# ScalarE's queue reordered, fine rows loaded in three parts, and rotated x issued one quarter ahead, in a two-layer CIN kernel

## The chip, the cores and the metric

The kernel runs on one core of one Trainium2 chip. The metric is the time of one execution in device microseconds. Three runs of the kernel before took 1810.71, 1812.01 and 1814.22 us, median 1812.01.

## The reference

The input x has 1024 samples of 64 fields with 32 elements each. Every layer multiplies x's fields with the fields of a hidden tensor, pair by pair, and mixes the products with weights (a compressed interaction network). Layer one pairs x with itself and gives 128 outputs; after the ReLU, 64 of them ("direct") go to the result and 64 ("hidden") are paired with x in layer two. The result is the sum of both over the 32 elements, a 1024 x 128 matrix.

```python
def layer(x0, hidden, W, b, n_fields, h_prev):
    Wr = W.reshape(W.shape[0], n_fields, h_prev)
    z = jnp.einsum('ofh,bef,beh->boe', Wr, x0, hidden) + b[:, None]
    return jax.nn.relu(z)
x0 = jnp.transpose(x, (0, 2, 1))
z1 = layer(x0, x0, W1, b1, 64, 64)               # 128 outputs
direct1, nxt = z1[:, :64, :], z1[:, 64:, :]
z2 = layer(x0, jnp.transpose(nxt, (0, 2, 1)), W2, b2, 64, 64)   # 64 outputs
y = jnp.sum(jnp.concatenate([direct1, z2], axis=1), axis=-1)
```

## The kernel before

**Layout.** x lies in DRAM as 64 fields (written twice, so that a window of 64 rows may wrap) by 32768 columns, a column being one element of one sample. The columns are worked in 32 chunks of 1024. For a chunk, products of pairs of fields are made on 128 partitions: the *fine* rows (x_fine, four tiles of 1024 columns, 2 MB) hold x rotated by 0 to 7 fields, two rotations to a tile, and the *coarse* rows (x_coarse, or h_base and h_coarse for layer two) hold x or hidden rotated by a multiple of 8. One coarse tile times the four fine tiles gives four product tiles. Layer one needs four coarse tiles for a chunk, since pairs with x are symmetric, and layer two eight. The squares of x are a matter of their own: two short matmuls with diagonal weights, for each half.

**Quarters.** The loop of every engine runs over q, a quarter of a chunk: one layer-one group (group1(q)) and two layer-two groups, g = 2q - 10 and 2q - 9, of the chunk before or the one before that (LAG = 10). There are 128 quarters and five more for layer two's rest.

**Who does what in a quarter.**
- VectorE multiplies: the product of quarter q for layer one (L287, 4 x 1024 columns), then the two for layer two (L296; of the odd one only three tiles, as GpSimd makes the fourth). Between them it sums the read results (reduce1 L301, reduce2 L306).
- ScalarE copies each coarse tile into PSUM ahead of VectorE (copy1 L419 for x, copy2 L433 for hidden; two PSUM buffers, so a copy waits until the product two before it is done), rounds the four layer-one product tiles to fp32r (round_high, L440), makes the squares (L408), and reads the sums out of PSUM: hidden (read_hidden, L451), direct (read_direct, L458), layer two (read_z2, L466).
- GpSimd makes what the rounding left over (rest, L231), tile by tile, after each rounding; then the fourth tile of the odd layer-two product (help2, L242).
- TensorE multiplies with the weights: for each layer-one tile and half, high times w_hi, high times w_lo, low times w_hi (L345, 24 matmuls a quarter), waiting for each tile's remainder; then 32 fp32 matmuls of layer two (L358). A chunk begins with the squares (L331), which start a new sum in PSUM and so wait until the direct sums of the chunk before have been read (z1_read).
- SyncE issues nearly all DMAs, in order, one queue: rotated hidden (L192, SBUF to SBUF, HC = 3 buffers), fine rows (L166, FINE = 3 chunks), coarse x (L174, XC = 2 buffers), the result (L200).

**What sets the order.** Each engine's program is written out by hand; an engine works its queue strictly in order, and semaphores join the engines. Pair buffers limit how far VectorE runs ahead: an odd layer-two product waits until TensorE has used the group three before (PAIRS2 = 3), a layer-one product until the one two before is used.

**Where the change touches.** In ScalarE's loop, in the first quarter of a chunk (q % 4 == 0), read_hidden of the chunk before stands ahead of the first rounding, and read_direct ahead of copy1; squares for the next chunk come at the end of the third quarter (q % 4 == 2); read_z2 is at the end of the second quarter (q % 4 == 1). On SyncE, a quarter issues rotated hidden for two groups, in the second quarter the fine rows of the next chunk (two DMAs of 1 MB), and then coarse x of quarter q + 2, two DMAs of 256 KB, once copy1(q) has freed the buffer. The rotated-hidden loads wait among other things for the copy of a group and, for odd groups, for GpSimd's help.

Of the kernel before, what the change touches and what calls it, by code (L numbers as in the profile page):

```python
# [4 lines left out]
B, F, E = 1024, 64, 32  # L5
H1, H2 = 64, 64
O1 = 2 * H1
N = B * E
P = 128
CH = 1024  # L10
HALF = CH // 2
NCH = N // CH
# [5 lines left out]
NA = 4  # L18
L1G = 4
# [3 lines left out]
NQ = NCH * L1G  # L23
# [4 lines left out]
FINE = 3  # L28
# [3 lines left out]
XC = 2  # L32
# [4 lines left out]
def first_g(q):  # L37
    return 2 * q - LAG
# [6 lines left out]
def seq1(q):  # L45
    return q + min(max(first_g(q), 0), NG)


def seq2(g):
    return min((g + LAG) // 2 + 1, NQ) + g  # L50


def is_helped(g):
    return g % 2 == 1 or g > first_g(NQ - 1)


def helped(g):
    return sum(is_helped(k) for k in range(g + 1))


def x_rows(xT, r, c):

    return xT[r:r + F, c * CH:(c + 1) * CH]


def cin_program(nc, xT, w1f, w1r, w1d, w2t, b1, b2, y):
# [7 lines left out]
    with ctx:  # L74
        def sb(name, shape, dtype=fp32):
            return ctx.enter_context(nc.sbuf_tensor(name, shape, dtype))

        def sem(name):
            return ctx.enter_context(nc.semaphore(name))

        x_fine = sb("x_fine", [P, FINE, NA, CH])
# [32 lines left out]
        fine_ready = [sem(f"fine_ready{k}") for k in range(FINE)]  # L114
# [30 lines left out]
        block = ctx.enter_context(nc.Block())  # L145

        def fine_count(c):
            return 32 * (c // FINE + 1) - (32 if c % FINE == 0 else 0)

        def hc_index(g):  # L150
            return (g // L2G) * (L2G - 1) + g % L2G - 1

        @block.sync
        def _(sp):
            def load_fine(c):
                if c >= NCH:
                    return
                if c >= FINE:

                    last = (c - FINE) * L2G + L2G - 1  # L160
                    sp.wait_ge(pairs_made, seq2(last) + 1)
                    sp.wait_ge(helped_made, helped(last))
                    sp.wait_ge(squares_made, 2 * (c - FINE + 1))
                for u in range(2):
                    source = bass.AP(xT.tensor, u * N + c * CH, [[N, F], [2 * N, NA], [1, CH]])
                    sp.dma_start(x_fine[F * u:F * u + F, c % FINE], source).then_inc(fine_ready[c % FINE], 16)  # L166

            def load_coarse(q):
                if q >= NQ:
                    return  # L170
                if q >= XC:
                    sp.wait_ge(copied, seq1(q - XC) + 1)
                for u in range(2):
                    sp.dma_start(x_coarse[F * u:F * u + F, q % XC],  # L174
                                 x_rows(xT, 8 * (q % L1G + 1), q // L1G)).then_inc(xc_ready[q % XC], 16)

            def rotate_hidden(last):

                b = last % L2G
                if b == 0 or last < -3:  # L180
                    return
                g = last + (HC if b + HC < L2G else HC + 1)
                if g >= NG:
                    return
                j = hc_index(g)
                sp.wait_ge(hidden_made, 2 * (g // L2G + 1))
                if last >= 0:
                    sp.wait_ge(copied, seq2(last) + 1)
                    if is_helped(last):
                        sp.wait_ge(helped_made, helped(last))  # L190
                for u in range(2):
                    sp.dma_start(h_coarse[F * u:F * u + F, j % HC],  # L192
                                 h_base[8 * (g % L2G):8 * (g % L2G) + F, :]).then_inc(hc_ready[j % HC], 16)

            y_v = y.rearrange("(g c h b) o -> g h c b o", g=NCH // GRP, c=GRP, h=2)

            def store(g):
                sp.wait_ge(y_copied, g + 1)
                for h in range(2):
                    sp.dma_start(y_v[g, h], y_sb[:, h * O1:h * O1 + O1]).then_inc(y_stored, 16)  # L200

            load_coarse(0)
            for a in range(NA):
                for u in range(2):
                    sp.dma_start(x_fine[F * u:F * u + F, 0, a],
                                 x_rows(xT, 2 * a + u, 0)).then_inc(first_fine[a], 16)
            load_coarse(1)
            load_fine(1)
            load_fine(2)
            for q in range(LAST_Q + 1):  # L210
                rotate_hidden(first_g(q))
                rotate_hidden(first_g(q) - 1)
                if q % L1G == 1 and q >= 9:
                    load_fine((q - 9) // L1G + FINE)
                load_coarse(q + XC)
                if q % (L1G * GRP) == 14 and q > 14:
                    store((q - 14) // (L1G * GRP) - 1)
            store(NCH // GRP - 1)
            sp.wait_ge(y_stored, 16 * 2 * (NCH // GRP))
# [170 lines left out]
        def _(act):  # L390
# [30 lines left out]
            def copy2(g):  # L421
                if not 0 <= g < NG:
                    return
                s = seq2(g)
                if g % L2G == 0:
                    act.wait_ge(hidden_made, 2 * (g // L2G + 1))
                    source = h_base[:]
                else:
                    j = hc_index(g)
                    act.wait_ge(hc_ready[j % HC], 32 * (j // HC + 1))  # L430
                    source = h_coarse[:, j % HC]
                act.wait_ge(pairs_made, s - 1)
                nc.scalar.activation(coarse_ps[:, s % 2], source, ACT.Copy).then_inc(copied, 1)  # L433

            def round_high(q, a):
                t = q * NA + a
                act.wait_ge(pairs_made, seq1(q) + 1)
                if t >= HIGHS:
                    act.wait_ge(tiles1_used, t - HIGHS + 1)
                nc.scalar.activation(high1[:, t % HIGHS], pairs1[:, q % PAIRS1, a], ACT.Copy).then_inc(hi_made, 1)  # L440

            def read_hidden(c):
                act.wait_ge(tiles1_used, (c + 1) * L1G * NA)
                if c > 0:

                    j = hc_index(c * L2G - 1)
                    act.wait_ge(hc_ready[j % HC], 32 * (j // HC + 1))
                    if is_helped((c - 1) * L2G):
                        act.wait_ge(helped_made, helped((c - 1) * L2G))
                for h in range(2):  # L450
                    nc.scalar.activation(h_base[F * h:F * h + F, :], z1[H1:O1].rearrange("p h n -> p (h n)"),  # L451
                                         ACT.Relu, bias=b1_sb[H1:O1, :]).then_inc(hidden_made, 1)

            def read_direct(c):
                if c > 0:
                    act.wait_ge(reduced1, c)
                for h in range(2):
                    rd = nc.scalar.activation(relus[F * h:F * h + F, 0, :], z1[0:H1, h, :], ACT.Relu,  # L458
                                              bias=b1_sb[0:H1, :])
                rd.then_inc(z1_read, 1)  # L460

            def read_z2(c):
                act.wait_ge(pairs2_used, (c + 1) * L2G)
                if c > 0:
                    act.wait_ge(reduced2, c)
                nc.scalar.activation(relus[:, 1, :], z2[:, :], ACT.Relu, bias=b2_sb[:]).then_inc(z2_read, 1)  # L466
# [22 lines left out]
            for q in range(LAST_Q + 1):  # L489
                copy2(first_g(q))  # L490
                if q < L1G:
                    round_w1(q)
                if q % L1G == 0 and 0 < q <= NQ:
                    read_hidden(q // L1G - 1)
                if q < NQ:
                    round_high(q, 0)
                copy2(first_g(q) + 1)
                if q < NQ:
                    round_high(q, 1)
                if q % L1G == 0 and 0 < q <= NQ:  # L500
                    read_direct(q // L1G - 1)
                copy1(q + 1)
                if q < NQ:
                    round_high(q, 2)
                    round_high(q, 3)
                if q % L1G == 2 and q // L1G + 1 < NCH:
                    square(q // L1G + 1)
                if q % L1G == 1 and q >= 9:
                    read_z2((q - 9) // L1G)
                if q % (L1G * GRP) == 12 and q > 12:  # L510
                    copy_out((q - 12) // (L1G * GRP) - 1)
            read_z2(NCH - 1)
# [36 lines left out]
```

## Time and profile before

| What | Value |
|---|---|
| median of three runs | 1812.01 us |
| the profiled execution, its own time | 1814.63 us |
| its span, first to last instruction | 1812.8 us |
| TensorE busy | 1698.7 us (94%) |
| VectorE busy | 1585.7 us (87%) |
| GpSimd busy | 1524.8 us (84%) |
| ScalarE busy | 1058.0 us (58%) |
| DMA moved | 256.69 MB, mean 142 GB/s |
| TensorE's granted clock, mean | 0.992 |

Times are in microseconds from the start of the span. Busy times leave out waiting. In a timeline row stand start, duration, engine, line, operation, what is written and read, sizes and count; the bracket gives the idle time before it and what ended it. A list of waits says which engine and line waited for which other, the total, how often, and the longest. A matmul's end is modelled, so it may show longer than the spacing of two.

### The profile page before, as it was taken

To read this page: it belongs to the slowest core of one execution; us is meant where nothing else is said; L and a number is where in the kernel's file an instruction comes from. 1 tells how busy PE (TensorE), PEld (TensorE's weight loads), DVE (VectorE), ACT (ScalarE), POOL (GpSimd) and SP (SyncE) were. 2 spreads that over 40 slices of the span, in tenths; PEclk is the share of its full clock that TensorE was granted. 3 is DMA by queue.
4 is the path that set the end of the run, shared out by engine and by line. 5 is a ranking of instruction groups with operands and counts; after the bars stand their busy time and mean duration, and the time that the engine had idled before them with its cause. 6 is when DMAs were issued, how large, how long until landed. Compare 5 with 4: busy or idle time off the path is not lost.

```text
span 1812.8 us, 19492 instructions
## 1 busy us (share of the span) xinstructions
PE 1698.7 (94%) x7304; PEld 854.8 (47%) x7304; DVE 1585.7 (87%) x460; ACT 1058.0 (58%) x1129; POOL 1524.8 (84%) x651
## 2 busy tenths in 40 slices
PE   2599999999999999999999999999999999999997
PEld 1345445445445445445454445445445445445442
DVE  3599988999898899898898899998998999898985
ACT  2565656665656665656665656665656665656641
POOL 3789889889889889889889889889889889889883
PEclk9799999999999999999999999999999999999999
DMA  9346665576765576765576665576665576665532
GB/s 228 90 106 158 154 146 130 131 162 149 162 145 129 132 165 143 163 145 129 131 162 142 160 145 132 128 162 147 158 146 129 130 163 149 160 145 130 132 94 52
DMA packets 76767, 256.69 MB, mean 142 GB/s; under 512 B 12928, under 2 KB 14080, under 8 KB 76544
## 3 DMA queue, kind: packets, MB, share of 16 engines
q1 hardware_dynamic: 74912, 252.23, 60.2%
q10 hardware_dynamic: 1760, 3.21, 0.8%
q8 instruction: 57, 0.93, 0.2%
q14 instruction: 38, 0.31, 0.1%
HBM read 137.43 MB, written 0.52 MB: 76 GB/s over the span
## 4 chain that ended last, share of the span: by engine, by line
PE 29%; DMA 23%; POOL 16%; ACT 14%; issue 10%; SPq 5%; DVE 2%; ACTq 1%; DVEq 0%; POOLq 0%
DMA x_coarse<-xT 23%; PE z L358 15%; PE z L345 14%; POOL low L231 12%; ACT high L440 6%; POOL pairs L242 4%; SPq L166 3%; ACT relus L458 2%; ACT h_base L451 2%; SPq L192 2%; ACT coarse_ps L433 2%; ACT coarse_ps L419 2%; SPq L174 1%; DVE pairs L296 1%; DVE pairs L287 1%
## 5 line engine op out<-in xcount | busy, mean ns | idle before, releaser
L231 POOL TENSOR_TENSOR low<-pairs,high 128x1024 fp32r<-128x1024 f32 x512 | 1212.5, 2398 | 254.3 <-ACT high L440 251.9
L296 DVE TENSOR_TENSOR pairs<-x_fine,coarse_ps 128x3072 f32<-128x3072 f32 (+1 forms) x256 | 988.6, 3863 | 166.6 <-PE z L358 115.1
L358 PE MATMUL z<-pairs,w 128*64 128x512 f32 x4096 | 908.4, 596 | 6.5 <-DVE pairs L296 5.7
L440 ACT ACTIVATE high<-pairs 128x1024 fp32r<-128x1024 f32 x512 | 523.7, 1047 | 191.5 <-DVE pairs L287 184.2
L287 DVE TENSOR_TENSOR pairs<-x_fine,coarse_ps 128x4096 f32<-128x4096 f32 x127 | 560.6, 4414 | 23.7 <-ACT coarse_ps L419 23.7
L358 PEld LDWEIGHTS z<-pairs,w 128*64 128x64 f32 x4096 | 283.3, 137 | 567.0 <-issue 555.6
L345 PE MATMUL z<-high,w_hi 128*128 128x512 f32 x1024 | 428.0, 418 | 83.6 <-POOL low L231 83.5
L345 PE MATMUL z<-high,w_lo 128*128 128x512 f32 x1024 | 402.2, 393 | 0.0
L345 PE MATMUL z<-low,w_hi 128*128 128x512 f32 x1024 | 401.0, 392 | 0.0
L242 POOL TENSOR_TENSOR pairs<-x_fine,h_coarse 128x1024 f32<-128x1024 f32 x132 | 318.2, 2411 | 18.8 <-ACT coarse_ps L433 16.2
L345 PEld LDWEIGHTS z<-high,w_hi 128*128 128x128 f32 x1024 | 192.9, 188 | 263.8 <-POOL low L231 117.9
L433 ACT ACTIVATE coarse_ps<-h_coarse 128x1024 f32<-128x1024 f32 x224 | 227.7, 1017 | 98.2 <-DVE pairs L296 61.6
L419 ACT ACTIVATE coarse_ps<-x_coarse 128x1024 f32<-128x1024 f32 x128 | 130.9, 1023 | 210.8 <-DMA x_coarse<-xT 119.7
L345 PEld LDWEIGHTS z<-low,w_hi 128*128 128x128 f32 x1024 | 193.2, 189 | 43.2
L345 PEld LDWEIGHTS z<-high,w_lo 128*128 128x128 f32 x1024 | 193.7, 189 | 31.7
L451 ACT ACTIVATE h_base<-z,b_sb 64x1024 f32<-64x1024 f32 x64 | 71.0, 1110 | 152.4 <-PE z L345 151.6
L466 ACT ACTIVATE relus<-z,b_sb 128x512 f32<-128x512 f32 x32 | 22.1, 689 | 82.7 <-PE z L358 82.7
L331 PE MATMUL z<-squares,diag 64*128 64x512 f32 x128 | 38.0, 672 | 18.7 <-ACT squares L408 12.9
L458 ACT ACTIVATE relus<-z,b_sb 64x512 f32<-64x512 f32 x64 | 43.7, 683 | 1.2
L408 ACT ACTIVATE squares<-x_fine 64x512 f32<-64x512 f32 x64 | 39.9, 623 | 0.8
L433 ACT ACTIVATE coarse_ps<-h_base 128x1024 f32<-128x1024 f32 x32 | 32.3, 1010 | 0.0
L301 DVE TENSOR_REDUCE sums<-relus 128x16 f32<-128x512 f32 x32 | 21.7, 680 | 10.6 <-ACT relus L458 10.6
(18 smaller groups left out, 61.9 us busy)
## 6 DMA issues: line engine op xcount, KB each, us to landing
h_coarse<-h_base SPq DMA_DIRECT2D x448, 256.0 KB, 4.4
x_coarse<-xT SPq DMA_DIRECT2D x256, 256.0 KB, 5.4
x_fine<-xT SPq DMA_DIRECT2D x62, 1024.0 KB, 12.2
x_fine<-xT SPq DMA_DIRECT2D x8, 256.0 KB, 10.3
pairs<-w1f ACTq DMA_DIRECT2D x4, 256.0 KB, 15.7
pairs<-w1r ACTq DMA_DIRECT2D x4, 256.0 KB, 18.4
w<-w2t ACTq DMA_DIRECT2D x1, 1024.0 KB, 31.5
y<-y_sb SPq DMA_DIRECT2D x8, 64.0 KB
```

The source lines that it names most:

```text
L166: sp.dma_start(x_fine[F * u:F * u + F, c % FINE], source).then_inc(fine_ready[c % FINE], 16)
L231: nc.gpsimd.tensor_tensor(low1[:, q % PAIRS1, a], pairs1[:, q % PAIRS1, a], high1[:, t % HIGHS].bitcast(fp32), ALU.subtract).then_inc(lo_m ...
L242: nc.gpsimd.tensor_tensor(pairs2[:, g % PAIRS2, NA - 1], x_fine[:, (g // L2G) % FINE, NA - 1], coarse, ALU.mult).then_inc(helped_made, 1)
L287: nc.vector.tensor_tensor(pairs1[:, q % PAIRS1], x_fine[:, c % FINE], spread(s), ALU.mult).then_inc(pairs_made, 1)
L296: nc.vector.tensor_tensor(pairs2[:, g % PAIRS2, 0:n], x_fine[:, c % FINE, 0:n], spread(s, n), ALU.mult).then_inc(pairs_made, 1)
L345: mm = nc.tensor.matmul(z1[:, h, :], w[:, k * NA + a, :], p[:, h * HALF:(h + 1) * HALF], start=False, stop=(k == L1G - 1 and a == NA - 1 a ...
L358: mm = nc.tensor.matmul(z2[F * h:F * h + F, :], w2[:, NA * b + a, :], pairs2[:, g % PAIRS2, a, h * HALF:(h + 1) * HALF], start=(b == 0 and ...
L419: nc.scalar.activation(coarse_ps[:, s % 2], x_coarse[:, q % XC], ACT.Copy).then_inc(copied, 1)
L433: nc.scalar.activation(coarse_ps[:, s % 2], source, ACT.Copy).then_inc(copied, 1)
L440: nc.scalar.activation(high1[:, t % HIGHS], pairs1[:, q % PAIRS1, a], ACT.Copy).then_inc(hi_made, 1)
L451: nc.scalar.activation(h_base[F * h:F * h + F, :], z1[H1:O1].rearrange("p h n -> p (h n)"), ACT.Relu, bias=b1_sb[H1:O1, :]).then_inc(hidde ...
L458: rd = nc.scalar.activation(relus[F * h:F * h + F, 0, :], z1[0:H1, h, :], ACT.Relu, bias=b1_sb[0:H1, :])
```

## The change

On ScalarE, in a chunk's first quarter, the first two roundings come ahead of read_hidden, and read_direct comes after copy1 and the third rounding. read_z2 moves from the end of the second quarter to a place behind the first hidden copy of the third. The squares move from the end of the third to the end of the fourth quarter.

On SyncE, fine rows of a later chunk are loaded in three parts: tiles 0 and 1 (two DMAs of 512 KB) in the second quarter, tile 2 (two of 256 KB) in the third, tile 3 in the fourth; all count on the same semaphore, which now reaches 96 for such a load. Coarse x is issued for quarter q + 3 instead of q + 2 in quarter q; the buffer count stays at two, so that the issue waits for copy1(q + 1).

```diff
         def fine_count(c):
-            return 32 * (c // FINE + 1) - (32 if c % FINE == 0 else 0)
+            return 96 * (c // FINE) + (0 if c % FINE == 0 else 32)
...
-            def load_fine(c):
+            def load_fine(c, a, n):
...
-                if c >= FINE:
+                if c >= FINE and a == 0:
...
-                    source = bass.AP(xT.tensor, u * N + c * CH, [[N, F], [2 * N, NA], [1, CH]])
-                    sp.dma_start(x_fine[F * u:F * u + F, c % FINE], source).then_inc(fine_ready[c % FINE], 16)
+                    source = bass.AP(xT.tensor, (2 * a + u) * N + c * CH, [[N, F], [2 * N, n], [1, CH]])
+                    sp.dma_start(x_fine[F * u:F * u + F, c % FINE, a:a + n], source).then_inc(fine_ready[c % FINE], 16)
...
-            load_fine(1)
-            load_fine(2)
+            load_fine(1, 0, NA)
+            load_fine(2, 0, NA)
+            load_coarse(2)
             for q in range(LAST_Q + 1):
                 rotate_hidden(first_g(q))
                 rotate_hidden(first_g(q) - 1)
                 if q % L1G == 1 and q >= 9:
-                    load_fine((q - 9) // L1G + FINE)
-                load_coarse(q + XC)
+                    load_fine(q // L1G + 1, 0, 2)
+                elif q % L1G > 1 and q >= 9:
+                    load_fine(q // L1G + 1, q % L1G, 1)
+                load_coarse(q + XC + 1)
...
                 copy2(first_g(q))
                 if q < L1G:
                     round_w1(q)
+                if q % L1G == 2 and q >= 10:
+                    read_z2((q - 10) // L1G)
+                if q < NQ:
+                    round_high(q, 0)
+                copy2(first_g(q) + 1)
+                if q < NQ:
+                    round_high(q, 1)
                 if q % L1G == 0 and 0 < q <= NQ:
                     read_hidden(q // L1G - 1)
-                if q < NQ:
-                    round_high(q, 0)
-                copy2(first_g(q) + 1)
-                if q < NQ:
-                    round_high(q, 1)
+                copy1(q + 1)
+                if q < NQ:
+                    round_high(q, 2)
                 if q % L1G == 0 and 0 < q <= NQ:
                     read_direct(q // L1G - 1)
-                copy1(q + 1)
-                if q < NQ:
-                    round_high(q, 2)
+                if q < NQ:
                     round_high(q, 3)
-                if q % L1G == 2 and q // L1G + 1 < NCH:
+                if q % L1G == L1G - 1 and q // L1G + 1 < NCH:
                     square(q // L1G + 1)
-                if q % L1G == 1 and q >= 9:
-                    read_z2((q - 9) // L1G)
```

## Rows read from the trace of the kernel before

**Rows 1.** The page's busy times: engine, us, share of span, instructions.

```profile
PE 1698.7 (94%) x7304; PEld 854.8 (47%) x7304; DVE 1585.7 (87%) x460; ACT 1058.0 (58%) x1129; POOL 1524.8 (84%) x651
```

**Rows 2.** The list of waits: who waited for whom, us, times, longest.

```profile
ACT coarse_ps L419 <- DMA x_coarse<-xT: 119.7, 30, 19.9
...
PE z L345 <- POOL low L231: 83.5, 110, 16.0
```

**Rows 3.** Stretches B, S, A second, first, third: length, TensorE's busy time; sums.

```profile
sum 835.71, PE 835.17 PEld 262.63; mean PE 7.02 PEld 2.21
...
sum 31.78, PE 31.78 PEld 9.03 DVE 31.78 ACT 31.05 POOL 31.78; mean PE 1.06 PEld 0.30 DVE 1.06 ACT 1.03 POOL 1.06
...
sum 170.13, PE 170.11 PEld 132.73; mean PE 5.67 PEld 4.42
...
895.76:902.89 7.13, 6.25 (x24) 4.27 (x24) 1.00 0.29 78
...
sum 213.76, PE 187.49 PEld 128.13; mean PE 6.25 PEld 4.27
...
922.60:929.08 6.48, 5.95 (x24) 4.34 (x24) 1.00 0.71 165
...
1738.51:1744.17 5.66, 5.66 (x24) 4.42 (x24) 1.00 0.41 93
sum 199.36, PE 180.56 PEld 129.54; mean PE 6.02 PEld 4.32
```

**Rows 4.** ScalarE's timeline in a chunk's first quarter.

```profile
887.79 2.25 ACT L451 ACTIVATE h_base<-z,b_sb 64x1024 f32<-64x1024 f32 x2 [4.54 <-PE z L345]
890.06 1.06 ACT L440 ACTIVATE high<-pairs 128x1024 fp32r<-128x1024 f32 x1
891.02 1.01 ACT L433 ACTIVATE coarse_ps<-h_coarse 128x1024 f32<-128x1024 f32 x1
891.97 1.04 ACT L440 ACTIVATE high<-pairs 128x1024 fp32r<-128x1024 f32 x1
893.03 1.38 ACT L458 ACTIVATE relus<-z,b_sb 64x512 f32<-64x512 f32 x2
894.31 1.01 ACT L419 ACTIVATE coarse_ps<-x_coarse 128x1024 f32<-128x1024 f32 x1
```

**Rows 5.** VectorE's timeline in the same quarter.

```profile
882.04 4.41 DVE L287 TENSOR_TENSOR pairs<-x_fine,coarse_ps 128x4096 f32<-128x4096 f32 x1
886.37 4.42 DVE L296 TENSOR_TENSOR pairs<-x_fine,coarse_ps 128x4096 f32<-128x4096 f32 x1
```

**Rows 6.** ScalarE's timeline: a third quarter, and the last chunk's third quarter.

```profile
920.58 1.03 ACT L419 ACTIVATE coarse_ps<-x_coarse 128x1024 f32<-128x1024 f32 x1 [3.25 <-DMA x_coarse<-xT]
...
1735.24 1.03 ACT L419 ACTIVATE coarse_ps<-x_coarse 128x1024 f32<-128x1024 f32 x1 [2.03 <-DVE pairs L296]
```

**Rows 7.** GpSimd's help in that third quarter; coarse x's line around 931.

```profile
927.39 2.41 POOL L242 TENSOR_TENSOR pairs<-x_fine,h_coarse 128x1024 f32<-128x1024 f32 x1
...
L174 SPq DMA_DIRECT2D x_coarse<-xT x2: 775/994/1213, 931.0 to 932.3; - x2
...
DMA to landing us min/median/max: 4.3/4.5/4.6
```

**Rows 8.** VectorE's timeline in the second and third quarters.

```profile
906.66 3.35 DVE L296 TENSOR_TENSOR pairs<-x_fine,coarse_ps 128x3072 f32<-128x3072 f32 x1 [1.99 <-PE z L358]
...
914.86 7.84 DVE L296 TENSOR_TENSOR pairs<-x_fine,coarse_ps 128x4096 f32<-128x4096 f32 x2
```

**Rows 9.** Fine rows' lines: two 1-MB loads around 905, eight 256-KB at the start.

```profile
L166 SPq DMA_DIRECT2D x_fine<-xT x2: 632/834/1037, 904.9 to 905.6; - x2
...
DMA to landing us min/median/max: 8.7/10.7/12.8
...
DMA to landing us min/median/max: 8.1/10.3/13.3
```

More of the change, by code:

```diff
@@ L492, in _ @@
                     round_w1(q)
-                if q % L1G == 0 and 0 < q <= NQ:
-                    read_hidden(q // L1G - 1)
+                if q % L1G == 2 and q >= 10:
+                    read_z2((q - 10) // L1G)
                 if q < NQ:
@@ L500, in _ @@
                 if q % L1G == 0 and 0 < q <= NQ:
-                    read_direct(q // L1G - 1)
+                    read_hidden(q // L1G - 1)
                 copy1(q + 1)
@@ L504, in _ @@
                     round_high(q, 2)
+                if q % L1G == 0 and 0 < q <= NQ:
+                    read_direct(q // L1G - 1)
+                if q < NQ:
                     round_high(q, 3)
-                if q % L1G == 2 and q // L1G + 1 < NCH:
+                if q % L1G == L1G - 1 and q // L1G + 1 < NCH:
                     square(q // L1G + 1)
-                if q % L1G == 1 and q >= 9:
-                    read_z2((q - 9) // L1G)
                 if q % (L1G * GRP) == 12 and q > 12:
```

## Prediction

> **What bounds the kernel now.** The page's busy shares come first [rows 1]: TensorE is busy for 1698.7 of 1812.8 us and VectorE for 1585.7. No engine is full, but TensorE is near enough that the question is where its 6% goes. The list of waits names two candidates [rows 2]: TensorE's layer-one products wait 83.5 us for GpSimd's remainders, and ScalarE waits 119.7 us for coarse x. Whether these cost time is read from TensorE's own rhythm. In each quarter it runs 24 layer-one matmuls (I call this stretch A) and then 32 layer-two ones (B); ahead of a chunk's first A stands the short squares stretch S. Cutting the trace at those borders, for the 30 chunks after the start-up, gives one sum per kind [rows 3]. The 119 B stretches sum to 835.71, 7.02 each; S is 1.06 each (31.78 over 30); A of the second quarters is 170.13 over 30, 5.67 each, and the fourth quarters are alike. That is A without a gap: 24 matmuls end to end. A of the first quarters sums to 213.76 and of the third to 199.36. So against 170.13 the first quarters lose 43.63 us and the third 29.23, together 72.9. Those are the only two leaks between 136 and 1757 us.
>
> Why the first quarter leaks is seen in ScalarE's timeline [rows 4]. The previous A ends and B begins at 895.76 - 1.06 - 7.02 = 887.68. ScalarE has idled 4.54 us by then, because the next thing in its queue is the read of hidden, which needs that A's end. It runs from 887.79 for 2.25 us; only then, at 890.06, comes the first rounding, though VectorE had its input ready at 882.04 + 4.41 = 886.45 [rows 5]. GpSimd's remainders start late, and TensorE runs dry. In the third quarter the copy of coarse x starts at 920.58 after 3.25 us of waiting for its DMA [rows 6]; the roundings 2 and 3 stand behind it. The quarter at 1738.51, where ScalarE's copy waited 2.03 us for VectorE and not for a DMA, took 5.66 [rows 3, 6].
>
> **The roundings ahead of the read of hidden.** The instructions are the same; only their order changes. Take the differences of rows 4 as the slot of each: a rounding to a copy 0.96, a copy to a rounding 0.95, a rounding to a read of sums 1.06, the read of hidden 2.27, the read of direct 1.38 to its end and 1.28 to the next. The first product ends at 886.45 and the first rounding can start at 886.49; copy of hidden 887.45; second rounding 888.40; read of hidden 889.46 (its A has ended 1.8 us before, so the wait is gone); copy of x 891.73, whose PSUM half is free since VectorE's 886.37 + 4.42 = 890.79 [rows 5]; third rounding 892.74 (the slot of a copy is 0.95 to 1.06 here; I take 1.01); read of direct 893.80; fourth rounding 895.08, done 896.1. GpSimd needs 2.4 us for each remainder (the same size as its help at 927.39 [rows 7]): the four end near 890, 892.4, 896.2 and 898.6.
>
> What is late next: the read of direct, 893.03 to 894.41 today, now ends at 893.80 + 1.38 = 895.18. S waits for it and would otherwise start with B's end at 894.70. With 0.05 for the hand-over TensorE starts S at 895.23, 0.53 late. A then starts at 896.29 and needs its fourth tile 4.25 us in, at 900.5, when GpSimd has been done for 1.9 us: no gap. The first quarter so gains 1.45 - 0.53, 43.63 - 30 x 0.53 = 27.7 us in all. The bounds of the new wait: 0, if ScalarE runs as much earlier elsewhere, and 1.38, if the read were to stand wholly behind B. VectorE's sum over direct starts 0.5 later, but its next odd product waits for TensorE anyway (1.99 us at 906.66 [rows 8]), so this is hidden. The loads of rotated hidden wait for the read of hidden, which ends at 891.73 instead of 890.04: 1.7 later. Their four DMAs occupy SyncE for some 3 us and the copy that needs the later pair came at 901.34 in this chunk; that is cover enough, for DMAs in an idle queue land within 4.3 to 4.6 us of issue [rows 7]. If that cover were gone, each us would go to VectorE's 1.99.
>
> **Coarse x one quarter further ahead.** The two DMAs of a quarter are now issued as soon as the copy two quarters before has freed the buffer, instead of behind the rotated-hidden loads of the next quarter. In the third quarter they had landed last because 2 MB of fine rows stood ahead. Now they have more than a quarter to land. ScalarE's copy then waits for VectorE alone: the product at 914.86 ends after 4.41, so the copy starts at 919.35, 1.23 earlier than 920.58 [rows 6, 8]. GpSimd's two remainders and TensorE's last tile follow 1.23 earlier, and the loss to be filled is 922.60:929.08, 6.48 - 5.67 = 0.81 [rows 3]. I take all 29.23 as gained; the undisturbed quarter with 5.66 [rows 3] is the evidence. Bounds: 0 and 29.23. On SyncE the wait for the copy holds back only loads that wait for a later ScalarE copy, so it costs nothing there.
>
> **Fine rows in three parts, squares a quarter later.** Today's 2 MB go out in the second quarter; now 1 MB goes there, 0.5 MB in the third and 0.5 MB in the fourth. Only the last part is near a deadline. It is queued behind the rotated-hidden pair of the fourth quarter, which waits for GpSimd's help in the third (927.39 + 2.41 = 929.80 [rows 7]). Today the coarse-x pair has that very place: issued at 931.03 and 932.3, landed 4.6 and 4.3 later, so at 936.6, 6.8 after the help's end [rows 7]. With the copy 1.23 earlier the help ends at 928.57, and a pair of the same size lands at 935.38. Who waits: VectorE's first product of the next chunk, and ScalarE's squares. VectorE's need: an odd product starts 3.77 after a B starts (906.66 against 902.89 [rows 3, 8]) and the next product follows 3.35 - 0.08 = 3.27 after that (products overlap by 0.08, as 886.37 against 886.45); the third quarter's B would begin at 902.89 + 2 x 12.69 = 928.27, so 935.31. The last part is 0.07 late, 0.1 with the hand-over. This delays the product, the roundings and the read of direct behind it, so S: 29 x 0.1 = 2.9 us. The 0.53 shifts both sides alike and cancels. The bounds: the pair lands up to 0.5 earlier (nothing lost), or as late as the fastest 256-KB load of fine rows at the start, 8.1 us after its issue instead of 4.3 [rows 9], 3.8 later: 29 x 3.8 = 110 us. I take the row of the same place and size. ScalarE's squares are two short reads of the same rows, and behind them stands a copy of 1.0 that VectorE needs only after that first product, 4.4 us after the landing: hidden; if the squares took as long as two copies, 2.0, the two would still fit, and without this cover up to 3.0 us a chunk would be lost.
>
> On parts of a load the trace shows: two 1-MB DMAs issued at 904.9 and 905.6 landed 8.7 and 12.8 later, 4.8 us apart; two 256-KB ones issued at 931.0 and 932.3 landed 1.0 apart, so four of these take no longer than one large [rows 7, 9]. The Trainium skill ("DMA: Bandwidth & Descriptors", section Bandwidth) speaks against the split: transfers should be 1 MiB or more, and its table falls from 78% of peak at 1 MB to 32% at 64 KB. By that table's 138 GB/s at 64 KB a 256-KB DMA would take 1.9 us (an estimate from that page), 0.9 longer than the spacing I used, so the second would land 1.8 later and 29 x 1.8 = 52 of the 54 us below would be gone. The trace does not agree: 1.0 us apart is 262 GB/s.
>
> **The read of z2 and the ends.** It moves from ahead of a hidden copy to behind it. It waits for the B that ends at 902.89 + 7.02 = 909.91, and TensorE needs it after the next A, 5.67 later; a copy of 1.0 more in front of it leaves over 3 us for a half-size read. So nothing; if that cover failed, a copy's 1.0 in each chunk, 30 us, and if the earlier copy helped someone, as much the other way. The first 136 us are set by the first fine loads and GpSimd and change by under 1 us; the tail behind 1757 us has none of the moved work on its path. I count both as 0.
>
> **Sum.** 43.63 + 29.23 - 15.9 - 2.9 = 54.1 us. The profiled execution took 1814.63 with a span of 1812.8, so 1760.5 and 1758.7; the median of the runs is 1812.01, 2.6 below that execution, so **1758**.
>
> **Rivals.** (1) The read of direct is no new wait and the fine rows come in time: 1812 - 72.9 = 1739. For it: ScalarE is busy only 58%. Against: the queue order above has no idle time to shorten between 886.5 and 895.2.
> (2) Half of it: the third quarter's loss stays, because VectorE becomes the bound there (its 1585.7 us would be 90% of 1758 [rows 1]), giving 1758 + 29 = 1787; or the last fine part is 1 us later than reckoned, which also gives 1758 + 29 = 1787. Against the former: the row with 5.66.
> (3) The other side: the last fine part comes so late that VectorE, and with it everything up to S, waits for it in every chunk. It decides from 54/29 = 1.9 us of added lateness; at 3.8, the start-up rows' figure, the time is 1758 + 110 = 1868. For it: the margin is -0.1 us by my own sum, where today's single load has landed 17 us before its need. Against: the queue is idle at that time and today's pair in the same place landed in 4.3 to 4.6.
> (4) Nothing measurable comes of it: the small parts take longer each and the last lands 1.9 later, which by rival 3's working leaves 1812. Against: the spacing of 1.0 us. (The page's rule above would come to about this.)
>
> **Chances.** The forecast, 1748 to 1772: 0.62. Rival 1: 0.08. Rival 2: 0.19. Rival 3: 0.07. Rival 4: 0.04. Faster by over 0.2% (3.6 us, about what a measurement of this kernel can tell from none) are the first three, 0.89; same 0.04; slower 0.07. The range for 8 in 10 takes in the forecast, rival 2 and part of rival 1: 1742 to 1795.
>
> **What would show it.** In the changed profile: A of the first and third quarters near 5.67; ScalarE's read of hidden without a wait for TensorE; S preceded by some 0.5 us of TensorE waiting for the read of direct, a row that is hardly there now; no wait of ScalarE for coarse x after the start; VectorE's first product of a chunk, or the squares, waiting for the fine rows for some tenths. I am wrong if a first A still waits for GpSimd, if VectorE waits for fine rows by more than a microsecond, or if a B waits for VectorE.

## The result and the profile after

The changed kernel takes 1765.26 us (median of four runs, 1762.28 to 1765.94) against 1813.05 in the same comparison: a ratio of 0.9735, 95% interval 0.9718 to 0.9752, 47.8 us faster. Forecast was 1758, that is 54 us. The profiled span fell from 1812.8 to 1763.2.

TensorE's rhythm, cut at the same borders as in [rows 3], in the changed kernel; the sums are of stretch B (119), S (30), A of the first quarters (30) and A of the third (30):

```profile
sum 861.00, PE 837.70 PEld 263.48 DVE 769.73 ACT 632.66 POOL 746.23; mean PE 7.04 PEld 2.21 DVE 6.47 ACT 5.32 POOL 6.27
...
sum 31.73, PE 31.70 PEld 9.00 DVE 31.73 ACT 31.73 POOL 29.48; mean PE 1.06 PEld 0.30 DVE 1.06 ACT 1.06 POOL 0.98
...
sum 170.49, PE 170.49 PEld 132.85 DVE 170.49 ACT 78.91 POOL 160.79; mean PE 5.68 PEld 4.43 DVE 5.68 ACT 2.63 POOL 5.36
...
sum 169.86, PE 169.86 PEld 132.81 DVE 169.86 ACT 66.59 POOL 169.86; mean PE 5.66 PEld 4.43 DVE 5.66 ACT 2.22 POOL 5.66
```

Both leaks of [rows 3] are closed: the first quarters from 213.76 to 170.49, the third from 199.36 to 169.86, 72.8 us together. But the B stretches, 835.71 before, now sum to 861.00: 25.3 us of waiting have appeared between the last layer-two matmul of a fourth quarter and the squares. The list of waits of the changed kernel names it:

```profile
PE z L350 <- POOL low L236: 37.2, 15, 15.9
...
ACT squares L413 <- DMA x_fine<-xT: 33.5, 29, 2.2
...
PE z L336 <- ACT relus L463: 29.7, 31, 5.9
...
ACT coarse_ps L424 <- DMA x_coarse<-xT: 19.6, 1, 19.6
...
ACT h_base L456 <- PE z L350: 7.4, 2, 4.5
...
DVE pairs L292 <- DMA x_fine<-xT: 4.1, 7, 1.3
```

TensorE's wait for the read of direct (L463) stands 31 times where it was hardly there. ScalarE's wait for coarse x, 30 times and 119.7 us in [rows 2], is left once, at the start. New is ScalarE's wait for fine rows, in 29 chunks, and a shorter one of VectorE's products, 7 times and up to 1.3 us. What [rows 4] showed of ScalarE in a first quarter now reads, with TensorE's row behind it:

```profile
864.54 1.06 ACT L445 ACTIVATE high<-pairs 128x1024 fp32r<-128x1024 f32 x1 [2.11 <-DVE pairs L292]
865.51 1.01 ACT L438 ACTIVATE coarse_ps<-h_coarse 128x1024 f32<-128x1024 f32 x1
866.45 1.04 ACT L445 ACTIVATE high<-pairs 128x1024 fp32r<-128x1024 f32 x1
867.52 2.25 ACT L456 ACTIVATE h_base<-z,b_sb 64x1024 f32<-64x1024 f32 x2
869.79 1.03 ACT L424 ACTIVATE coarse_ps<-x_coarse 128x1024 f32<-128x1024 f32 x1
870.84 1.06 ACT L445 ACTIVATE high<-pairs 128x1024 fp32r<-128x1024 f32 x1
871.92 1.38 ACT L463 ACTIVATE relus<-z,b_sb 64x512 f32<-64x512 f32 x2
...
873.35 1.13 PE L336 MATMUL z<-squares,diag 64*128 64x512 f32 x4 [0.62 <-ACT relus L463]
```

The read of hidden has no wait any more; the queue runs without a break from 864.54; the read of direct ends at 873.30 and the squares start 0.05 later. In the next chunk the fine rows are seen late, at VectorE and at ScalarE:

```profile
909.21 3.35 DVE L301 TENSOR_TENSOR pairs<-x_fine,coarse_ps 128x3072 f32<-128x3072 f32 x1 [0.67 <-PE z L363]
912.67 4.42 DVE L292 TENSOR_TENSOR pairs<-x_fine,coarse_ps 128x4096 f32<-128x4096 f32 x1
...
912.66 1.29 ACT L413 ACTIVATE squares<-x_fine 64x512 f32<-64x512 f32 x2 [1.08 <-DMA x_fine<-xT]
```

VectorE's first product would follow its odd product 3.27 later, at 912.48; it starts at 912.67, together with the squares, when the last part has landed.

### The profile page after: what moved, and what is told of

Same layout as the page of the kernel before. It is cut to its first block, busy times and chain, and to the rows that moved or that the text cites. A ratio compares the mean times of both kernels' runs of the same rounds, so it can differ in the third digit from the quotient of the medians.

```text
span 1763.2 us, 19608 instructions
## 1 busy us (share of the span) xinstructions
PE 1673.1 (95%) x7304; PEld 863.7 (49%) x7304; DVE 1590.4 (90%) x460; ACT 1069.3 (61%) x1129; POOL 1530.0 (87%) x651
## 4 chain that ended last, share of the span: by engine, by line
DVE 28%; issue 18%; PE 15%; ACT 15%; DMA 10%; POOL 10%; SPq 3%; ACTq 1%; DVEq 0%; POOLq 0%
DVE pairs L292 15%; DVE pairs L301 11%; DMA x_fine<-xT 8%; PE z L363 7%; PE z L350 7%; POOL low L236 6%; ACT high L445 5%; POOL pairs L247 4%; ACT coarse_ps L424 3%; ACT relus L463 2%; ACT h_base L456 2%; DMA x_coarse<-xT 2%; SPq L194 2%; ACT coarse_ps L438 2%; SPq L168 1%
## 5 line engine op out<-in xcount | busy, mean ns | idle before, releaser
L363 PE MATMUL z<-pairs,w 128*64 128x512 f32 x4096 | 908.4, 596 | 4.8 <-DVE pairs L301 4.1
L350 PE MATMUL z<-high,w_hi 128*128 128x512 f32 x1024 | 416.9, 407 | 37.3 <-POOL low L236 37.2
L463 ACT ACTIVATE relus<-z,b_sb 64x512 f32<-64x512 f32 x64 | 43.7, 682 | 1.2
L336 PEld LDWEIGHTS z<-squares,diag 64*128 64x128 f32 x128 | 10.1, 192 | 69.6 <-ACT relus L463 56.6
## 6 DMA issues: line engine op xcount, KB each, us to landing
x_fine<-xT SPq DMA_DIRECT2D x4, 1024.0 KB, 30.9
w<-w2t ACTq DMA_DIRECT2D x1, 1024.0 KB, 31.7
```

What stands on the lines that cost most here:

```text
L336: mm = nc.tensor.matmul(z1[:, h, :], diag[F * h:F * h + F, :], squares[F * h:F * h + F, :], start=True, stop=False)
L350: mm = nc.tensor.matmul(z1[:, h, :], w[:, k * NA + a, :], p[:, h * HALF:(h + 1) * HALF], start=False, stop=(k == L1G - 1 and a == NA - 1 a ...
L363: mm = nc.tensor.matmul(z2[F * h:F * h + F, :], w2[:, NA * b + a, :], pairs2[:, g % PAIRS2, a, h * HALF:(h + 1) * HALF], start=(b == 0 and ...
```

## The experiments

Eight kernels ran; times are medians, with the span of the profiled execution.

| Run | Median us | Span us | Ratio to before, 95% interval |
|---|---|---|---|
| changed kernel | 1765.26 | 1763.2 | 0.9735 (0.9718 to 0.9752) |
| 1 fine rows in two parts | 1755.19 | 1751.8 | 0.9685 (0.9671 to 0.9699) |
| 2 read of direct one rounding later | 1802.85 | 1806.8 | 0.9955 (0.994 to 0.997) |
| 3 only ScalarE's order | 1756.34 | 1752.3 | 0.9695 (0.9679 to 0.9711) |
| 4 only the loads | 1784.25 | 1782.7 | 0.9846 (0.9832 to 0.9861) |
| 5 only coarse x ahead | 1783.74 | 1781.7 | 0.9851 (0.9834 to 0.9867) |
| 6 ScalarE's order, fine rows held back | 1811.02 | 1806.3 | 0.9994 (0.9984 to 1.0004) |
| 7 two parts, read of direct ahead of the copy | 1737.61 | 1736.4 | 0.9592 (0.9578 to 0.9606) |
| 8 ScalarE's order of run 7, loads as before | 1740.56 | 1739.6 | 0.9608 (0.9593 to 0.9622) |

**Run 1.** Is the last fine part late, and does it cost?

```diff
-            return 96 * (c // FINE) + (0 if c % FINE == 0 else 32)
+            return 64 * (c // FINE) + (0 if c % FINE == 0 else 32)
...
-                if q % L1G == 1 and q >= 9:
-                    load_fine(q // L1G + 1, 0, 2)
-                elif q % L1G > 1 and q >= 9:
-                    load_fine(q // L1G + 1, q % L1G, 1)
+                if q % L1G in (1, 2) and q >= 9:
+                    load_fine(q // L1G + 1, 2 * (q % L1G) - 2, 2)
```

> The changed kernel, but fine rows in two parts (tiles 0 and 1 in the second quarter, 2 and 3 in the third), so that the last part has a quarter more to land. Theory 1, the last fine part is late in most chunks and delays VectorE's first product, the roundings and the read of direct: TensorE's wait ahead of the squares falls from a mean of 0.86 to 0.60 us in all 30 chunks, ScalarE's squares no longer wait for fine rows (33.5 us now), the span falls by 7 to 8 us to about 1755.5. Rival, the read of direct simply takes longer in ScalarE's queue than I reckoned and the fine rows cost nothing: the wait stays at 0.86 and the span at 1763.

Measured: 10.1 us faster than the changed kernel by the medians, 11.4 by the spans. B's sum and the wait for the read of direct in this run:

```profile
sum 852.91, PE 837.82 PEld 263.54 DVE 762.37 ACT 649.73 POOL 744.58; mean PE 7.04 PEld 2.21 DVE 6.41 ACT 5.46 POOL 6.26
```

```profile
PE z L334 <- ACT relus L461: 21.5, 31, 5.9
```

861.00 - 852.91 = 8.1 us come from this wait. Most of the rest of the spans' difference lies behind the last layer-one stretch: this end takes 51.7 to 56.0 us in the ten traces, 54.3 in the changed kernel and 52.0 here. What is left of the wait is 852.91 - 835.71 = 17.2 us, 0.59 in each of the 29 B stretches that stand ahead of squares. So the late part cost 8.1 us and the order of ScalarE's queue 17.2.

**Run 2.** Does TensorE wait for the read of direct one to one?

```diff
                 if q < NQ:
                     round_high(q, 2)
+                if q < NQ:
+                    round_high(q, 3)
                 if q % L1G == 0 and 0 < q <= NQ:
                     read_direct(q // L1G - 1)
-                if q < NQ:
-                    round_high(q, 3)
```

> The changed kernel with the read of direct one rounding later, behind the fourth. Theory 1, the end of this read is what the squares on TensorE wait for, one to one: the read ends 0.94 us later, the wait ahead of the squares grows by as much in 30 chunks, 28 us in all, a span of 1791. Rival, TensorE has room there and the wait hides others: under 10 us, a span under 1773.

Measured: 37.6 us slower by the medians, more than either expected. Sums of B, S and A of the first quarters:

```profile
sum 890.50, PE 837.53 PEld 263.30 DVE 761.33 ACT 653.90 POOL 773.61; mean PE 7.04 PEld 2.21 DVE 6.40 ACT 5.49 POOL 6.50
...
sum 34.15, PE 34.09 PEld 9.44 DVE 34.15 ACT 26.65 POOL 34.15; mean PE 1.14 PEld 0.31 DVE 1.14 ACT 0.89 POOL 1.14
...
sum 178.58, PE 178.58 PEld 138.89 DVE 178.44 ACT 59.32 POOL 135.59; mean PE 5.95 PEld 4.63 DVE 5.95 ACT 1.98 POOL 4.52
```

The wait grew by 890.50 - 861.00 = 29.5 us, the 28 of theory 1. Another 10.5 us stand in S (+2.4) and in A behind it (+8.1), and TensorE is busy there: it is the clock (see the last section). Together that is 40.0 of the 43.6 us by which the spans of the two profiled executions differ; the other 3.6 lie ahead of these chunks and behind them.

**Run 3.** ScalarE's order without the loads' change.

This is the kernel before with the order of read_hidden, read_direct, read_z2 and the roundings of the changed kernel; SyncE's program and the squares' place are as before.

> The kernel before with ScalarE's new order of roundings and reads alone; loads, and the place of the squares, as before. Theory 1, the two leaks are independent: layer-one stretches of the first quarters 5.67 us, of the third still 6.6 (29 us lost in all), the squares on TensorE 0.60 late, no wait for fine rows; span 1812.8 - 43.4 + 18 = 1787. Rival, the third quarter's leak is an echo of the first: it goes as well, and the span is about 1758.

Measured: 1756.34. Theory 1 falls; the rival holds. The sums of A of the first and of the third quarters:

```profile
sum 170.17, PE 170.17 PEld 132.82 DVE 170.17 ACT 78.61 POOL 160.38; mean PE 5.67 PEld 4.43 DVE 5.67 ACT 2.62 POOL 5.35
...
sum 170.57, PE 170.57 PEld 132.53 DVE 170.57 ACT 95.86 POOL 170.57; mean PE 5.69 PEld 4.42 DVE 5.69 ACT 3.20 POOL 5.69
```

The third quarter's leak, 29.23 us, is gone with SyncE's program untouched. Why, is read on the timelines around the start of a second quarter, first in the kernel before and then in this run:

```profile
901.20 2.41 POOL L242 TENSOR_TENSOR pairs<-x_fine,h_coarse 128x1024 f32<-128x1024 f32 x1
...
903.70 1.12 SPq L192 DMA_DIRECT2D h_coarse<-h_base  x2
904.93 1.71 SPq L166 DMA_DIRECT2D x_fine<-xT  x2
906.68 1.56 SPq L174 DMA_DIRECT2D x_coarse<-xT  x2
```

```profile
1082.52 2.42 POOL L242 TENSOR_TENSOR pairs<-x_fine,h_coarse 128x1024 f32<-128x1024 f32 x1
...
1085.03 1.12 SPq L192 DMA_DIRECT2D h_coarse<-h_base  x2
1086.26 1.73 SPq L166 DMA_DIRECT2D x_fine<-xT  x2
1088.03 1.59 SPq L174 DMA_DIRECT2D x_coarse<-xT  x2
...
1102.29 1.03 ACT L419 ACTIVATE coarse_ps<-x_coarse 128x1024 f32<-128x1024 f32 x1 [2.03 <-DVE pairs L296]
```

SyncE's loads of this quarter stand behind GpSimd's help of the first quarter: in both kernels the first of them goes out 0.09 us after the help's end (903.61 and 1084.94). And the help comes earlier, as GpSimd's remainders ahead of it come earlier with ScalarE's roundings. Count from the end of the previous A, which is 887.68 in the rows of before and here 1079.05 - 0.60 - 7.02 = 1071.43 (the squares start at 1079.05). The fine rows went out 904.9 - 887.7 = 17.2 us after it [rows 9]; now 1086.26 - 1071.43 = 14.8. Coarse x, behind them, moves as much, 2.4 us, while its need moves only 0.8 (919.35 - 887.68 = 31.7 in the prediction; here 1102.29 - 1071.43 = 30.9). It was 1.2 late and is now in time: the copy waits for VectorE, not for the DMA. This holds for the chunk shown and most others; ScalarE still waits for coarse x 10 times after the start, where it was 29 times, and the third quarters' sum is 0.4 us above 170.13.

**Run 4.** The loads' change without ScalarE's order.

This is the changed kernel with ScalarE's order of read_hidden, read_direct, read_z2 and the roundings of the kernel before; the squares stay at the end of the fourth quarter.

> The kernel before with the loads alone changed (fine rows in three parts, coarse x one quarter ahead, the squares at the end of the fourth quarter as these parts need it); ScalarE's order of roundings and reads as before. Theory 1: the third quarters fall to 5.67 us, the first stay at 7.13, the squares on TensorE do not wait, since a product that is some tenths late is hidden behind the read of hidden; span 1812.8 - 29.4 = 1783. Rival, late fine rows cost their lateness in any order: 8 us more, 1791.

Measured: 1784.25, span 1782.7. Theory 1 holds to the microsecond; the rival's 1791 does not come. First and third quarters:

```profile
sum 213.82, PE 187.67 PEld 128.19 DVE 213.82 ACT 151.47 POOL 196.53; mean PE 6.26 PEld 4.27 DVE 7.13 ACT 5.05 POOL 6.55
...
sum 169.88, PE 169.88 PEld 132.83 DVE 169.88 ACT 66.62 POOL 169.88; mean PE 5.66 PEld 4.43 DVE 5.66 ACT 2.22 POOL 5.66
```

So the two halves do not add: alone the loads gain 28 us and ScalarE's order 56; together they gain 48.

**Run 5.** Which part of the loads closes the third quarter?

```diff
             load_fine(2)
+            load_coarse(2)
...
-                load_coarse(q + XC)
+                load_coarse(q + XC + 1)
```

> The kernel before with coarse x issued one quarter ahead and nothing else; fine rows whole. Theory 2 (after the third run: the third quarter's leak is coarse x landing behind 2 MB of fine rows, and anything that brings its landing forward against its need closes it): the third quarters fall to 5.67 us, the first stay at 7.13, span 1783 as with all of the loads' changes. Rival, the parts of the fine rows are what frees coarse x: third quarters stay at 6.6, span 1812.

Measured: 1783.74, with the same sums as run 4:

```profile
sum 213.76, PE 187.67 PEld 128.16 DVE 213.76 ACT 151.42 POOL 196.41; mean PE 6.26 PEld 4.27 DVE 7.13 ACT 5.05 POOL 6.55
...
sum 169.91, PE 169.91 PEld 132.86 DVE 169.91 ACT 91.70 POOL 169.91; mean PE 5.66 PEld 4.43 DVE 5.66 ACT 3.06 POOL 5.66
```

Issuing coarse x ahead of the fine rows is all that the loads gain in this order; splitting the fine rows adds nothing to it.

**Run 6.** ScalarE's order as in run 3, but the fine rows held back.

```diff
                 if q % L1G == 1 and q >= 9:
+                    if (q - 9) // L1G + FINE < NCH:
+                        sp.wait_ge(copied, seq1(q + 1) + 1)
                     load_fine((q - 9) // L1G + FINE)
```

> ScalarE's new order with the loads as before, but SyncE holds the 2 MB of fine rows (and coarse x behind them) until the copy of x in the second quarter is done, some 3.3 us later than they went out in the third run. Theory 2: coarse x then lands about 2.9 us after ScalarE could copy it, the third quarters lose some 2 us each again, 7.7 instead of 5.67, 60 us in all, span about 1812. Rival, the new order alone closes the leak, whatever the loads do: 5.67 and 1752.

Measured: 1811.02, no different from the kernel before. Third quarters, and ScalarE's wait for coarse x:

```profile
sum 224.08, PE 187.18 PEld 128.32 DVE 212.55 ACT 199.80 POOL 191.35; mean PE 6.24 PEld 4.28 DVE 7.08 ACT 6.66 POOL 6.38
```

```profile
ACT coarse_ps L421 <- DMA x_coarse<-xT: 143.7, 30, 19.1
```

7.47 each: the leak is back, and larger, with ScalarE's order that of run 3, the new place of read_z2 included. It is 53.5 us more than run 3's 170.57, about all that run 3 gained; that the time meets that of the kernel before is chance. With run 5 this shows the cause from both sides: the third quarter leaks when coarse x lands late behind the fine rows, and ScalarE's order closed it by making GpSimd, and so SyncE, earlier.

**Run 7.** Both waits of the changed kernel taken away.

```diff
-                copy1(q + 1)
-                if q < NQ:
-                    round_high(q, 2)
-                if q % L1G == 0 and 0 < q <= NQ:
-                    read_direct(q // L1G - 1)
-                if q < NQ:
-                    round_high(q, 3)
+                if q % L1G == 0 and 0 < q <= NQ:
+                    if q < NQ:
+                        round_high(q, 2)
+                    read_direct(q // L1G - 1)
+                    copy1(q + 1)
+                    if q < NQ:
+                        round_high(q, 3)
+                else:
+                    copy1(q + 1)
+                    if q < NQ:
+                        round_high(q, 2)
+                        round_high(q, 3)
```

The fine rows come in two parts, as in run 1.

> The changed kernel with fine rows in two parts and, in the first quarter, ScalarE's order read of hidden, third rounding, read of direct, copy of x, fourth rounding. The read of direct then ends some 6.5 us into TensorE's layer-two stretch of 7.02. Theory 1: the squares wait no more, every stretch on TensorE is without a gap, span 1751.8 - 17.7 = 1734. Rival, another wait stands right behind (GpSimd's remainders or VectorE's product, which has the copy of x later): first quarters over 5.8 us or the squares still 0.3 late, span over 1742.

Measured: 1737.61, 4.1% less than before, 27.7 us less than the changed kernel, and 17.6 less than run 1, from which it differs by ScalarE's order alone. B, A of the first, A of the third quarters:

```profile
sum 835.03, PE 835.03 PEld 263.03 DVE 759.33 ACT 634.92 POOL 759.84; mean PE 7.02 PEld 2.21 DVE 6.38 ACT 5.34 POOL 6.39
...
sum 170.08, PE 170.08 PEld 132.97 DVE 170.08 ACT 90.79 POOL 154.96; mean PE 5.67 PEld 4.43 DVE 5.67 ACT 3.03 POOL 5.17
...
sum 170.04, PE 170.04 PEld 132.94 DVE 170.04 ACT 66.70 POOL 170.04; mean PE 5.67 PEld 4.43 DVE 5.67 ACT 2.22 POOL 5.67
```

Each sum is TensorE's busy time: no gap is left in these 30 chunks. The read of direct stands one copy earlier than in the changed kernel:

```profile
908.77 1.06 ACT L443 ACTIVATE high<-pairs 128x1024 fp32r<-128x1024 f32 x1
909.86 1.38 ACT L461 ACTIVATE relus<-z,b_sb 64x512 f32<-64x512 f32 x2
911.14 1.01 ACT L422 ACTIVATE coarse_ps<-x_coarse 128x1024 f32<-128x1024 f32 x1
...
912.36 4.41 DVE L290 TENSOR_TENSOR pairs<-x_fine,coarse_ps 128x4096 f32<-128x4096 f32 x1
```

It begins 1.09 after the third rounding, as at 871.92 in the changed kernel; what has gone from in front of it is the copy of x. That copy now ends at 912.15, and VectorE's product that reads it starts at 912.36, so nobody waits for it here.

**Run 8.** The same order on ScalarE with the loads as before.

This is run 3 with ScalarE's order of run 7.

> The same order on ScalarE with the loads and the squares' place of the kernel before. Theory 2: coarse x landed 0.4 us ahead of its need in the third run; the chunk gets 0.6 shorter, so it lands 0.2 late, and the third quarters lose between 0 and 0.2 us: span 1735 to 1741. Rival, without the loads' change the third quarter's leak comes back in full, 0.9 us each: span about 1762.

Measured: 1740.56, span 1739.6, within the expected stretch, though the third quarters lose by single chunks (the longest took 6.40) and not evenly. Third quarters:

```profile
sum 173.87, PE 172.46 PEld 131.97 DVE 173.87 ACT 105.91 POOL 173.87; mean PE 5.75 PEld 4.40 DVE 5.80 ACT 3.53 POOL 5.80
```

3.8 us more than run 7's 170.04. Here, where the chunk is at its shortest, the loads' change (in two parts, with the squares' later place) is worth about 3 us.

## Why the prediction was right or wrong

The time lay within the range, and the direction and most of the size were right; not every step was. By its own steps:

- *The roundings ahead of the read of hidden.* Right in its slots: predicted was a queue from the first rounding to the end of the read of direct of 895.18 - 886.49 = 8.69 us, and the changed kernel shows 873.30 - 864.54 = 8.76. The leak of the first quarter closed, by 43.3 us against 43.63.
- *The read of direct as the next wait.* Right in kind, named with place and waiter. Predicted 0.53 a chunk, 15.9 us; run 1, in which only this wait is left, shows 0.59 a chunk, 17.2.
- *Coarse x one quarter ahead, 29.23 us.* This step failed as an attribution. The third quarter's leak did close, but I booked its gain to the loads, as a sum of its own. Run 3 shows that ScalarE's order closes it alone. I followed the new order as far as GpSimd's remainders and never to the help behind them, on which SyncE's loads wait; the 2.4 us by which these moved were not in my working. Had I taken the change apart by this, the loads would have been worth nothing on top and, by the last fine part, a loss: run 3, without them, is 8.9 us faster than the changed kernel. The loads alone do close the leak (run 5), so the sum holds for the whole change; taken by halves it does not. For ScalarE's half alone the same working gives 43.63 - 15.9 = 27.7 us, and run 3 gained 56.
- *Fine rows in three parts.* The margin was seen (0.07 us late), the term mis-sized: 2.9 us predicted, 8.1 measured by run 1. The margin was also finer than the working: the 919.35 in it holds 0.08 us beyond 914.86 + 4.41 that is not named. The two DMAs of the last part, in two chunks of the changed kernel, with the list of DMA queues while the later of these was under way:

```profile
L168 SPq DMA_DIRECT2D x_fine<-xT x2: 699/934/1170, 907.2 to 908.4; - x2
...
DMA to landing us min/median/max: 4.2/4.3/4.4
```

```profile
L168 SPq DMA_DIRECT2D x_fine<-xT x2: 688/988/1289, 1170.0 to 1170.7; - x2
...
DMA to landing us min/median/max: 4.7/5.4/6.1
```

```profile
q8 instruction: 1, 0.02, 1.0%
```

  In the first of them the pair takes 5.4 us from its first issue to its last landing (908.4 + 4.2 - 907.2), where the pair that I took it from took 5.6, and VectorE is 912.67 - 912.48 = 0.19 late instead of 0.1. In 24 of the 29 chunks the pair takes 5.4 to 5.7 us, so there the duration was right. In the other five it takes 5.9 to 6.8, and TensorE waits 1.08 to 1.96 us ahead of the squares instead of 0.55 to 0.90; by these lengths the five make up about half of the 8.1 us. A working from one chunk does not hold them, and in the second chunk above one of my own signs of being wrong came: VectorE waited 1.3 us for fine rows. In all five the list of DMA queues has a packet of instructions being moved while the pair is under way, as in the row above. In six of the other 24 it has one too, without delay, and in the other 18 none. So the delay goes together with loads of instructions; that they cause it is not shown.
- *Rivals.* Rival 1, without a new wait, did not come; run 7 shows what it would have needed: another order on ScalarE, and fine rows that come in time. Its 1739 is the time of run 7 within 2 us. Rival 2's first half, a third quarter that stays, did not come; its second half, late fine rows, did in part. Rival 3's mechanism is the same at a size that it did not reach. Rival 4 put the lateness on the size of the DMAs. On this the trace stands against the rule of the Trainium skill as I weighed it ("DMA: Bandwidth & Descriptors", section Bandwidth): the two 256-KB DMAs issued at 907.2 and 908.4 landed 1.0 us apart, as in [rows 7], and not the 1.9 that I had estimated from that page's table. Run 1 changes the size of the parts and their place in the queue together, so it does not tell the two apart; the landings speak against the size.
- *The read of z2*, counted as nothing, cost nothing: in run 7 it stands in its new place and TensorE has no gap.
- *The ends* were counted as 0. The stretch behind the last layer-one stretch takes 51.7 to 56.0 us in the ten traces; why, I leave open.

## What to carry to other kernels

Cut the bottleneck engine's time at the loop's own borders and sum each kind of stretch: two leaks of 44 and 29 us stood out at once, and so did the new one. But two leaks in one loop are not two terms of a sum until the moved work has been followed through every queue that waits for it, DMA issues included; a version of the change with one half alone tells it in one run. When a read is put behind other work to free that work, look at who waits for the read and leave ahead of it only what is needed first: here the order read of hidden, rounding, read of direct, copy of x was worth 17.6 us more than the tested one (run 7 against run 1).

## What the runs showed of the hardware

Within these chunks TensorE's clock fell in run 2 alone, where the squares waited longest. Around one such wait, with the granted clock ahead of the DMA share in each row (B, the wait, S, A):

```profile
1206.44:1213.46 7.02, 7.02 (x33) 2.20 (x32) 7.02 (x3) 6.56 (x7) 4.74 (x2) 1.00 0.04 10
1213.46:1216.56 3.10, 0.06 (x2) 0.00 (x0) 0.92 (x2) 3.06 (x5) 2.32 (x2) 0.99 1.01 215
1216.56:1218.57 2.01, 2.01 (x5) 0.51 (x5) 2.01 (x2) 0.86 (x1) 2.01 (x2) 0.50 0.90 226
```

```profile
1218.57:1224.82 6.25, 6.25 (x26) 4.91 (x24) 6.25 (x2) 2.96 (x3) 4.78 (x3) 0.89 0.61 155
```

TensorE stood still for 3.10 us; the squares behind it ran at a granted clock of 0.50, which is 1.2 GHz instead of 2.4, and took 2.01 us instead of 1.06; A behind them, with a mean clock of 0.89, took 6.25 instead of 5.67. This happened in six of the 29 chunks: three times after the longest waits, of 3.11 to 3.62 us, and three times after waits of 1.82 to 2.12, there only during S or A; after one of 2.27 the clock stayed at 1.00. Over the run it added about 10 us to the 29.5 by which the wait had grown, so a wait ahead of TensorE was dearer here than its own length. In the changed kernel, whose longest such wait in these chunks is 1.96, S sums to 31.73 as before: nothing of the kind.
